# A semaphore and a maximum of its own for each of the two banks of the query-row logits

## The chip, the cores and the metric

The kernel runs on one core of a Trainium2 chip. The metric is the device time of one execution in microseconds (us), the median of several runs; less is better.

## What is computed

The input x is (1, 256, 256, 256): s = 256 positions, i = 256 columns, c = 256 channels. It is group-normalised and layer-normalised; then, for each of the 256 columns i, there is a gated self-attention over the 256 positions with 8 heads of 32, and the result is added to x:

```python
q, k, v = heads(m_norm @ wq.T), heads(m_norm @ wk.T), heads(m_norm @ wv.T)
gate = sigmoid(heads(m_norm @ wg.T + bg))
logits = einsum('bihqd,bihkd->bihqk', q, k) / sqrt(32)
logits = where(pair_mask, logits, -1e9)
attn = softmax(logits, axis=-1)
o = einsum('bihqk,bihkd->bihqd', attn, v) * gate
out = x + (o @ wo.T + bo)
```

## The kernel before

Every engine has an instruction stream of its own, written out by hand, with semaphores between them. After a preamble (weights folded and transposed, group statistics of x in a first pass over it) the 256 columns are worked through as 128 pairs; `over_pairs` unrolls two pairs at each end and runs the rest in a loop of two pairs per turn. Column c = 2 * pair or 2 * pair + 1.

For each column the logits are computed twice. `run_sm` makes them with the queries on the partitions, for the maximum of each row: in unit 0 to 3 the heads `unit` and `unit + 4`, one in each of two PSUM banks (`sm_psum`, banks 2 and 3), 2 matmuls of 256 columns in each. VectorE's `maxes` reads both banks with one reduction, 128x1024 to 128x4, into `neg_max`, and raises `s_max`; the next unit of `run_sm` waits for it, since it writes the same banks. After the fourth unit `run_shift` transposes `neg_max` (it needs `s_max` of all four), VectorE splits it in a high and a low part (`split_shift`, L621 and L623), and ScalarE's queue sends both by DMA into two more rows of the stacked q (`send_shift`, L461). One column later `run_st` computes the logits with the keys on the partitions, the shift included (L849), ScalarE takes the exponential (L453), GpSimd adds the two key halves (L399), and TensorE does the sum over v (`run_weighted`, L864) and the row sums (`run_sums`, L879).

Between the units TensorE has other jobs (`run_job`, L780 to L809): the transposes of the normalised x two pairs ahead (zt), its q and k, v and g of the next pair, and the output projection of the pair before. They use two job banks, which VectorE and ScalarE drain: a high part on ScalarE (L438, L440), the rest on VectorE (zt_lo L630, stage_q and stage_k L634, v L639, out L648). VectorE's other work is the reciprocal of the row sums (L656), the gate (og_raw, L663) and the statistics of x (L601 to L608).

VectorE's order in the first half of a pair is: maximum, drain of k, drain of v, maximum, reciprocal, maximum, drain of v, gate, maximum, split, output. In the second half: reciprocal, maximum, zt_lo, maximum, zt_lo, output, maximum, gate, maximum, drain of q, split, drain of q and k, statistics. TensorE's order around it is: unit of `run_sm`, unit of `run_st`, a job, four times over, then `run_shift`.

GpSimd scales x by the group norm (L350, `scale_x`), shifts it (L356, `shift_x`), subtracts the mean and multiplies by the deviation (L370, L373), adds the output bias to the residual (L379, `add_bo`), adds keys (L399) and normalises (L387, L391). SyncE's queue issues, in one pair: the store (L237), 6 pieces of k (L252), a reciprocal row (L264, rsum_all), 6 pieces of k, the residual (L233, xb), a second reciprocal row, the next x (L230, after `scale_x` has used the buffer), the mask row (L257) after q has been drained, and 12 pieces of q (L244).

Of the kernel before, what the change touches and what calls it, by code (L numbers as in the profile page):

```python
# [7 lines left out]
ALU = mybir.AluOpType  # L8
ACT = mybir.ActivationFunctionType
X = mybir.AxisListType.X  # L10
# [22 lines left out]
def build_msa(nc, x, mask, ln_w, ln_b, wq, wk, wv, wg, bg, wo, bo, out):  # L33
    _, S, I, C = x.shape
    HD = wq.shape[0]
    NQ = S // P
# [20 lines left out]
    with ctx:  # L57
        def sb(name, shape, dt=F32):
            return ctx.enter_context(nc.sbuf_tensor(name, shape, dt))

        def sem(name):
            return ctx.enter_context(nc.semaphore(name))
# [65 lines left out]
        neg_max = sb("neg_max", [P, NQ, NH])  # L128
# [9 lines left out]
        sm_psum = psum[:, 2:4, :]  # L138
# [35 lines left out]
        s_drained = {k: sem(f"s_{k}_drained") for k in KINDS}  # L174
        s_stack = [[sem(f"s_stack{b}_{g}") for g in range(4)] for b in range(2)]
        s_mask_row = [sem(f"s_mask_row{b}") for b in range(2)]
        s_sm = sem("s_sm")
        s_max = sem("s_max")
        s_shift = sem("s_shift")
        s_shift_row = sem("s_shift_row")  # L180
        s_st = sem("s_st")
# [345 lines left out]
        def _(dve):  # L527
# [49 lines left out]
            for g in range(GROUPS):  # L577
                last = nc.vector.bn_aggr(gn_part[:, g, :], gn_stats[:, g, :, :].rearrange("p j s -> p (j s)"))
# [30 lines left out]
                last.then_inc(s_row_stats, 1)  # L609

            def maxes(c, unit):
                dve.wait_ge(s_sm, 4 * c + unit + 1)
                dst = neg_max[:, :, :].rearrange("p q (m g) -> p m q g", g=4)[:, :, :, unit]
                nc.vector.tensor_reduce(dst, sm_psum.rearrange("p h (q k) -> p h q k", q=NQ), X, ALU.max, negate=True)\  # L614
                         .then_inc(s_max, 1)

            def split_shift(c):
                dve.wait_ge(s_filled["m"], c + 1)
# [55 lines left out]
            for unit in range(4):  # L674
                maxes(0, unit)
# [6 lines left out]
            def body(pair, half, par, first, left):  # L682
                c = 2 * pair
                maxes(c + 1, 0)
                if left >= 1:
                    if not first:
                        drain("k", 1, pair + 1, 1 - par)
                    drain("v", 0, pair + 1, 1 - par)
                maxes(c + 1, 1)
                if not first:  # L690
                    reciprocal(c - 1)
# [46 lines left out]
        def _(pe):  # L738
            pe.wait_ge(s_const, 1)
            pe.wait_ge(s_w_folded, 1)  # L740
            for n, name in enumerate("qkvgo"):
                for k in range(NC):
                    for m in range(NM):
                        last = nc.tensor.transpose(psum[:, n, k * HD + m * P:k * HD + (m + 1) * P],
                                                   w_nat[name][:, m, k * P:(k + 1) * P], ident[:, :])
                last.then_inc(s_w_transposed, 1)
            for a in range(MT):
                for q in range(NQ):
                    last = nc.tensor.transpose(psum[:, 5, a * S + q * P:a * S + (q + 1) * P],
                                               mask_bias[:, q, a * P:(a + 1) * P], ident[:, :])  # L750
            last.then_inc(s_w_transposed, 1)
            for m in range(NM):
                last = nc.tensor.matmul(psum[:, 6, m * P:(m + 1) * P], bias["v"][:, m:m + 1].to_broadcast([P, P]),
                                        ident[:, :], start=True, stop=True)
# [58 lines left out]

            def run_shift(c):

                pe.wait_ge(s_max, 4 * c + 4)
                if not (isinstance(c, int) and c < 2):
                    pe.wait_ge(s_rsum, c - 1)
                for q in range(NQ):
                    last = nc.tensor.transpose(m_psum[:, q * P:(q + 1) * P], neg_max[:, q, :], ident[:, :])  # L820
                last.then_inc(s_filled["m"], 1)

            def run_sm(c, col, half, par, unit):

                if not (isinstance(c, int) and c == 0 and unit == 0):
                    pe.wait_ge(s_max, 4 * c + unit)
                if col == 0:

                    for g in ((0,), (1,), (2, 3), ())[unit]:
                        pe.wait_ge(s_stack[par][g], 96 * (half + 1))  # L830
                    if unit == 0:
                        pe.wait_ge(s_mask_row[par], 16 * (half + 1))
                for h in range(2):
                    head = unit + 4 * h
                    for q in range(NQ):
                        last = nc.tensor.matmul(sm_psum[:, h, q * S:(q + 1) * S],  # L836
                                                qs[par][0:ROWS_MAX, head, col * S + q * P:col * S + (q + 1) * P],
                                                ks[par][0:ROWS_MAX, head, col * S:(col + 1) * S], start=True, stop=True)
                last.then_inc(s_sm, 1)

            def run_st(c, col, par, unit):

# [44 lines left out]
            for unit in range(4):  # L887
                run_sm(0, 0, 0, 0, unit)
            run_shift(0)
            for kind, number in [("zt", 0), ("zt", 1), ("q", 0), ("q", 1), ("k", 0), ("k", 1)]:  # L890
                run_job(kind, number, 0, 1, 0)

            def body(pair, half, par, first, left):
                c = 2 * pair
                for unit, (kind, number) in enumerate([("v", 0), ("v", 1), ("g", 0), ("g", 1)]):
                    run_sm(c + 1, 1, half, par, unit)
                    run_st(c, 0, par, unit)
                    if left >= 1:
                        run_job(kind, number, pair, 1, par)
                run_shift(c + 1)  # L900
                if not first:
                    run_job("out", 0, pair, -1, par)
# [6 lines left out]
                if left >= 1:  # L909
                    run_sm(c + 1, 0, next_half, 1 - par, 0)  # L910
# [14 lines left out]
                if left >= 1:  # L925
                    run_shift(c + 1)
# [36 lines left out]
```

## Time and profile before

| | |
|---|---|
| median of 3 runs | 4246.94 us (4246.87 to 4248.51) |
| the profiled execution | 4254.26 us, its span 4252.5 us |
| TensorE matmul busy | 3860.5 us, 91% |
| TensorE weight loads busy | 3217.0 us, 76% |
| GpSimd busy | 3406.5 us, 80% |
| VectorE busy | 3117.6 us, 73% |
| ScalarE busy | 1822.0 us, 43% |
| mean granted TensorE clock | 0.966 of full speed |

The span is the time from the first to the last instruction of the one profiled execution. Busy time is the sum of the durations of an engine's instructions; the idle time before an instruction is put down to what released it. PE is TensorE's matmuls, PEld its weight loads, DVE VectorE, ACT ScalarE, POOL GpSimd, and SPq the DMA queue of SyncE. L614 is line 614 of the kernel.

### The profile page before, as it was taken

What the parts mean: (1) busy time and instruction counts of PE and PEld (TensorE: products, weight loads), DVE (VectorE), ACT (ScalarE), POOL (GpSimd) and SP (SyncE); (2) the same over time, 40 slices, a digit from 0 to 9 for tenths busy, and PEclk for the clock granted to TensorE, in tenths of its full rate; (3) what the DMA queues carried; (4) which work ended last, traced back from release to release, by engine and by line L of the source; (5) the groups of instructions that cost most, each with busy time, mean ns of one, the idle gap of its engine ahead of it and who ended that gap; (6) DMA issues with size and microseconds to landing.
All of it is one profiled execution on the core that took longest, in us unless ns stands there. A gap on an engine that the chain in (4) does not pass through costs nothing.

```text
span 4252.5 us, 104616 instructions
## 1 busy us (share of the span) xinstructions
PE 3860.5 (91%) x36896; PEld 3217.0 (76%) x36896; DVE 3117.6 (73%) x5327; ACT 1822.0 (43%) x2305; POOL 3406.5 (80%) x1937
## 2 busy tenths in 40 slices
PE   0039999999999999999999999999999999999997
PEld 0037888888888888888888888888888888888886
DVE  7946777777777777777777777777777777777775
ACT  0014444444444444444444444444444444444443
POOL 0037888888888888888888888888888888888886
PEclk6569999999999999999999999999999999999998
DMA  7826666666666666667666666666666666666664
GB/s 302 353 68 162 169 184 170 182 170 182 175 177 180 173 182 171 185 168 185 167 185 169 185 169 181 176 178 179 173 182 172 186 169 185 169 184 170 185 165 123
DMA packets 439286, 764.39 MB, mean 180 GB/s; under 512 B 69452, under 2 KB 108492, under 8 KB 437196
## 3 DMA queue, kind: packets, MB, share of 16 engines
q1 hardware_dynamic: 394200, 742.98, 63.2%
q10 hardware_dynamic: 45056, 21.00, 1.8%
q8 instruction: 19, 0.31, 0.0%
q14 instruction: 11, 0.09, 0.0%
HBM read 272.70 MB, written 84.16 MB: 84 GB/s over the span
## 4 chain that ended last, share of the span: by engine, by line
PE 28%; SPq 19%; issue 16%; POOL 14%; DMA 12%; DVE 9%; ACTq 1%; ACT 1%; POOLq 0%; DVEq 0%
SPq L244 11%; PE psum L788 9%; SPq L252 6%; PE psum L836 6%; PE psum L849 5%; DMA rsum_all<-rsum_rows 5%; DMA qs<-shift 4%; POOL key_sums L399 4%; POOL xn L356 3%; PE psum L809 3%; PE psum L799 2%; POOL og L387 2%; POOL og_lo L391 2%; DMA xs<-in_x_dram 2%; POOL xn L350 2%
## 5 line engine op out<-in xcount | busy, mean ns | idle before, releaser
L614 DVE TENSOR_REDUCE neg_max<-psum 128x4 f32<-128x1024 f32 x1024 | 1251.1, 1222 | 150.6 <-PE psum L836 131.5
L453 ACT ACTIVATE probs<-psum 128x1024 f32<-128x1024 f32 x1024 | 1048.3, 1024 | 677.6 <-PE psum L849 676.6
L399 POOL TENSOR_TENSOR key_sums<-probs 128x1024 f32<-128x1024 f32 x512 | 1220.7, 2394 | 24.9 <-ACT probs L453 22.3
L836 PE MATMUL psum<-ks,qs 97*128 97x256 f32 x4096 | 697.6, 293 | 68.0 <-DVE neg_max L614 59.5
L849 PE MATMUL psum<-qs,ks 99*128 99x256 f32 x4096 | 682.2, 289 | 40.7 <-DMA qs<-shift 34.8
L836 PEld LDWEIGHTS psum<-ks,qs 97*128 97x128 f32 x4096 | 576.1, 190 | 162.1 <-DVE neg_max L614 125.2
L849 PEld LDWEIGHTS psum<-qs,ks 99*128 99x128 f32 x4096 | 560.2, 190 | 87.8 <-DMA qs<-shift 61.6
L469 ACT ACTIVATE og_hi<-og 128x512 fp32r<-128x512 f32 x256 | 161.7, 632 | 1031.5 <-POOL og L387 1031.5
L864 PE MATMUL psum<-probs,v 128*32 128x256 f32 x8192 | 496.8, 383 | 1.2 <-issue 1.2
L379 POOL TENSOR_TENSOR xb<-xb,bo_row 128x1024 f32<-128x1024 f32 x128 | 307.6, 2403 | 224.1 <-DMA xb<-in_x_dram 224.1
L391 POOL TENSOR_TENSOR og_lo<-og,og_hi 128x512 fp32r<-128x512 f32 x256 | 327.7, 1280 | 189.9 <-ACT og_hi L469 189.9
L656 DVE RECIPROCAL rsum<-psum 128x128 f32<-128x128 f32 x256 | 244.1, 953 | 247.1 <-PE psum L879 247.1
L387 POOL TENSOR_TENSOR og<-og_raw,rsum_all 128x512 f32<-128x512 f32 x256 | 329.6, 1287 | 89.8 <-DMA rsum_all<-rsum_rows 84.8
L601 DVE BATCH_NORM_STATS2 row_stats<-xn 128x6 f32<-128x256 f32 x512 | 180.0, 414 | 286.5 <-POOL xn L356 286.5
L864 PEld LDWEIGHTS psum<-probs,v 128*32 128x32 f32 x8192 | 240.2, 110 | 198.0 <-issue 49.4
L350 POOL TENSOR_TENSOR xn<-xt,gn_scale_row 128x1024 f32<-128x1024 f32 x128 | 307.0, 2398 | 32.6 <-PE psum L780 31.3
L809 PE MATMUL psum<-w_hi_o,og_hi 128*128 128x256 f32 x1024 | 312.5, 305 | 8.6 <-POOL og_lo L391 7.5
L356 POOL TENSOR_TENSOR xn<-xn,gn_shift_row 128x1024 f32<-128x1024 f32 x128 | 305.4, 2386 | 0.2
L799 PE MATMUL psum<-w_lo_v,zt_hi 128*128 128x256 f32 x1024 | 290.0, 283 | 0.0
L799 PE MATMUL psum<-w_hi_v,zt_lo 128*128 128x256 f32 x1024 | 289.3, 283 | 0.0
L799 PE MATMUL psum<-w_hi_v,zt_hi 128*128 128x256 f32 x1024 | 288.3, 282 | 0.1
L634 DVE SCALAR_TENSOR_TENSOR stage_k<-psum,bias_k,stage_k 128x512 fp32r<-128x512 f32 x256 | 191.2, 747 | 131.9 <-ACT stage_k L440 131.9
(127 smaller groups left out, 8112.1 us busy)
## 6 DMA issues: line engine op xcount, KB each, us to landing
qs<-stage_q SPq DMA_DIRECT2D x1536, 128.0 KB, 2.4
ks<-stage_k SPq DMA_DIRECT2D x1536, 128.0 KB, 3.0
xs<-in_x_dram SPq DMA_DIRECT2D x16, 4096.0 KB, 12.3
xt<-in_x_dram SPq DMA_DIRECT2D x128, 512.0 KB, 4.1
xb<-in_x_dram SPq DMA_DIRECT2D x128, 512.0 KB, 3.6
rsum_all<-rsum_rows SPq DMA_DIRECT2D x256, 256.0 KB, 3.0
out_dram<-xb SPq DMA_DIRECT2D x128, 512.0 KB, 2.9
rsum_rows<-rsum ACTq DMA_DIRECT2D x256, 64.0 KB, 2.3
```

What stands on the lines that cost most here:

```text
L244: sp.dma_start(dst.bitcast(F32), stage["q", part][32 * g:32 * g + 32, :, :].bitcast(F32))\
L356: nc.gpsimd.tensor_tensor(xn[:, :, :], xn[:, :, :], shifts, ALU.add).then_inc(s_affine, 1)
L387: nc.gpsimd.tensor_tensor(og[:, :, :], og_raw[:, :, :], rsum_all[:, b], ALU.mult).then_inc(s_og, 1)
L391: nc.gpsimd.tensor_tensor(ogt[b][1][:, :, :], og[:, :, :], ogt[b][0][:, :, :].bitcast(F32), ALU.subtract)\
L399: nc.gpsimd.tensor_tensor(key_sums[:, m, :, :], probs[:, m, 0, :, :], probs[:, m, 1, :, :], ALU.add)\
L453: nc.scalar.activation(probs[:, unit // 2, unit % 2, :, :].rearrange("p g q -> p (g q)"), st_psum.rearrange("p b n -> p (b n)"), ACT.Exp). ...
L614: nc.vector.tensor_reduce(dst, sm_psum.rearrange("p h (q k) -> p h q k", q=NQ), X, ALU.max, negate=True)\
L799: last = nc.tensor.matmul(ps[:, q * HD:(q + 1) * HD], lhs, w[:, c, :], start=(n == 0), stop=(n == 5))
L809: last = nc.tensor.matmul(ps[:, q * C:(q + 1) * C], ogt[number][a][:, m, q * P:(q + 1) * P], w[:, m, :], start=(n == 0), stop=(n == 5))
L836: last = nc.tensor.matmul(sm_psum[:, h, q * S:(q + 1) * S], qs[par][0:ROWS_MAX, head, col * S + q * P:col * S + (q + 1) * P], ks[par][0:RO ...
L849: last = nc.tensor.matmul(st_psum[:, g // 2, (g % 2) * S:(g % 2 + 1) * S], ks[par][0:ROWS_ALL, 4 * m + g, col * S + k * P:col * S + (k + 1 ...
L864: last = nc.tensor.matmul(o_psum[32 * g:32 * g + 32, m * S:(m + 1) * S], vt[par][:, col, k, h:h + HEAD_DIM], probs[:, m, k, g, :], start=( ...
```

## The change

The semaphores `s_sm` (logits ready) and `s_max` (maximum taken) become pairs, one for each bank. `maxes` takes the maximum of each bank with a reduction of its own, 128x512 to 128x2, each behind its own wait. `run_sm` waits ahead of each bank's two matmuls for that bank's maximum of the unit before, and raises that bank's semaphore after them; `run_shift` waits for both.

```diff
-        s_sm = sem("s_sm")
-        s_max = sem("s_max")
+        s_sm = [sem(f"s_sm{h}") for h in range(2)]
+        s_max = [sem(f"s_max{h}") for h in range(2)]
...
             def maxes(c, unit):
-                dve.wait_ge(s_sm, 4 * c + unit + 1)
-                dst = neg_max[:, :, :].rearrange("p q (m g) -> p m q g", g=4)[:, :, :, unit]
-                nc.vector.tensor_reduce(dst, sm_psum.rearrange("p h (q k) -> p h q k", q=NQ), X, ALU.max, negate=True)\
-                         .then_inc(s_max, 1)
+
+                for h in range(2):
+                    dve.wait_ge(s_sm[h], 4 * c + unit + 1)
+                    nc.vector.tensor_reduce(neg_max[:, :, unit + 4 * h], sm_psum[:, h, :].rearrange("p (q k) -> p q k", q=NQ),
+                                            X, ALU.max, negate=True).then_inc(s_max[h], 1)
...
             def run_shift(c):
 
-                pe.wait_ge(s_max, 4 * c + 4)
+                pe.wait_ge(s_max[0], 4 * c + 4)
+                pe.wait_ge(s_max[1], 4 * c + 4)
...
             def run_sm(c, col, half, par, unit):
 
-                if not (isinstance(c, int) and c == 0 and unit == 0):
-                    pe.wait_ge(s_max, 4 * c + unit)
...
                 for h in range(2):
                     head = unit + 4 * h
+                    if not (isinstance(c, int) and c == 0 and unit == 0):
+                        pe.wait_ge(s_max[h], 4 * c + unit)
                     for q in range(NQ):
                         last = nc.tensor.matmul(sm_psum[:, h, q * S:(q + 1) * S],
...
-                last.then_inc(s_sm, 1)
+                    last.then_inc(s_sm[h], 1)
```

On VectorE, at the start of the loop's first pair, the instructions stood so before (the wait is in brackets):

```order
L612 REGISTER_ALU
L614 TENSOR_REDUCE neg_max<-psum 128x2x2 [waits s_sm]
L633 ISA
L634 SCALAR_TENSOR_TENSOR stage_k_67<-psum,bias_k,stage_k_66 128x512 [waits s_k_hi]
L638 REGISTER_ALU
L639 TENSOR_TENSOR v<-psum,bv_row 128x512 [waits s_v_filled]
L612 REGISTER_ALU
L614 TENSOR_REDUCE neg_max<-psum 128x2x2 [waits s_sm]
```

and now:

```order
L614 REGISTER_ALU
L615 TENSOR_REDUCE neg_max<-psum 128x2 [waits s_sm0]
L615 TENSOR_REDUCE neg_max<-psum 128x2 [waits s_sm1]
L634 ISA
L635 SCALAR_TENSOR_TENSOR stage_k_67<-psum,bias_k,stage_k_66 128x512 [waits s_k_hi]
L639 REGISTER_ALU
L640 TENSOR_TENSOR v<-psum,bv_row 128x512 [waits s_v_filled]
L614 REGISTER_ALU
```

Each maximum has become two reductions in a row, with one register instruction ahead of both as before.

On TensorE, at the second unit of the same pair, before:

```order
L826 REGISTER_ALU
L836 MATMUL psum<-ks_52,qs_50 128x256 [waits s_max]
L836 MATMUL psum<-ks_52,qs_50 128x256 x3
L845 REGISTER_ALU
L849 MATMUL psum<-qs_50,ks_52 128x256 [waits s_exp]
```

and now:

```order
L836 REGISTER_ALU
L838 MATMUL psum<-ks_52,qs_50 128x256 [waits s_max0]
L838 MATMUL psum<-ks_52,qs_50 128x256
L838 MATMUL psum<-ks_52,qs_50 128x256 [waits s_max1]
L838 MATMUL psum<-ks_52,qs_50 128x256
L847 REGISTER_ALU
L851 MATMUL psum<-qs_50,ks_52 128x256 [waits s_exp]
```

The same four matmuls stand there in the same order; the third now waits as well.

## Rows read from the trace of the kernel before

**Rows 1.** The page: busy us (share of the span) xinstructions of each engine.

```profile
PE 3860.5 (91%) x36896; PEld 3217.0 (76%) x36896; DVE 3117.6 (73%) x5327; ACT 1822.0 (43%) x2305; POOL 3406.5 (80%) x1937
```

**Rows 2.** Waits of SyncE's DMA queue, 400 to 4200 us: total, times, longest.

```profile
SPq L230 <- POOL xn L350: 690.9, 122, 6.3
SPq L264 <- DMA rsum_rows<-rsum: 486.8, 124, 5.1
SPq L257 <- DVE stage_q L634: 41.5, 55, 6.6
```

**Rows 3.** Timeline of SyncE's queue: start us, us, engine, line, what.

```profile
2029.32 0.38 SPq L230 DMA_DIRECT2D xt<-in_x_dram  x1
2030.74 0.76 SPq L257 DMA_DIRECT2D ks<-mask_rows  x1
...
2049.80 0.39 SPq L233 DMA_DIRECT2D xb<-in_x_dram  x1
...
2060.87 0.38 SPq L230 DMA_DIRECT2D xt<-in_x_dram  x1
```

**Rows 4.** Timeline of GpSimd; in brackets the idle time before and its releaser.

```profile
2001.43 2.39 POOL L356 TENSOR_TENSOR xn<-xn,gn_shift_row 128x1024 f32<-128x1024 f32 x1
...
2053.56 2.41 POOL L379 TENSOR_TENSOR xb<-xb,bo_row 128x1024 f32<-128x1024 f32 x1 [2.24 <-DMA xb<-in_x_dram]
...
2058.27 2.40 POOL L350 TENSOR_TENSOR xn<-xt,gn_scale_row 128x1024 f32<-128x1024 f32 x1
```

**Rows 5.** Timeline of VectorE, the second drain of q.

```profile
2029.82 0.73 DVE L634 SCALAR_TENSOR_TENSOR stage_q<-psum,bias_q,stage_q 128x512 fp32r<-128x512 f32 x1
```

**Rows 6.** Timeline of VectorE, first half of the pair.

```profile
2005.60 1.20 DVE L614 TENSOR_REDUCE neg_max<-psum 128x4 f32<-128x1024 f32 x1
...
2009.09 0.95 DVE L656 RECIPROCAL rsum<-psum 128x128 f32<-128x128 f32 x1
2010.02 1.23 DVE L614 TENSOR_REDUCE neg_max<-psum 128x4 f32<-128x1024 f32 x1
2011.16 0.68 DVE L639 TENSOR_TENSOR v<-psum,bv_row 128x512 f32<-128x512 f32 x1
...
2012.37 1.23 DVE L614 TENSOR_REDUCE neg_max<-psum 128x4 f32<-128x1024 f32 x1
2014.55 0.41 DVE L621 CAST shift<-psum 8x256 fp32r<-8x256 f32 x1 [0.95 <-PE psum L820]
2015.00 0.41 DVE L623 TENSOR_TENSOR shift<-psum,shift 8x256 fp32r<-8x256 f32 x1
```

**Rows 7.** Waits of the weight loads, 400 to 4200 us: total, times, longest.

```profile
PEld psum L836 <- DVE neg_max L614: 109.8, 225, 1.3
...
PEld psum L849 <- DMA qs<-shift: 61.0, 115, 1.3
```

**Rows 8.** Timeline of TensorE's loads and matmuls, first half of the pair.

```profile
2006.85 0.53 PEld L836 LDWEIGHTS psum<-ks,qs 97*128 97x128 f32 x4 [0.87 <-DVE neg_max L614]
...
2007.31 0.55 PEld L849 LDWEIGHTS psum<-qs,ks 99*128 99x128 f32 x4
...
2013.81 0.08 PEld L820 LDWEIGHTS psum<-ident,neg_max 128*8 128x8 f32 x1
2014.04 0.38 PE L820 MATMUL psum<-ident,neg_max 128*8 128x128 f32 x2
```

**Rows 9.** Chain of waits: start us, us, what; an unstalled and a stalled unit.

```profile
2011.85 0.48 PE psum L836 x4
...
2026.17 0.64 PE psum L836 x4
```

**Rows 10.** Timeline of VectorE, second half of the pair.

```profile
2021.38 0.69 DVE L630 TENSOR_TENSOR zt_lo<-psum,zt_hi 128x512 fp32r<-128x512 f32 x1
2022.28 1.23 DVE L614 TENSOR_REDUCE neg_max<-psum 128x4 f32<-128x1024 f32 x1 [0.21 <-PE psum L836]
...
2024.80 1.22 DVE L614 TENSOR_REDUCE neg_max<-psum 128x4 f32<-128x1024 f32 x1
```

## Prediction, written before the changed kernel was run

> **What bounds the kernel now.** I read the busy shares first, then the queues' and engines' waits, then two pairs of columns in the timeline, 2001 to 2061 us. No engine is full: TensorE is busy 91% of the span and GpSimd 80% [rows 1]. So the bound must be a circle through several queues, and SyncE's waits show one [rows 2]: SP waits for GpSimd's scaled x (L350), for a stored row (L264), and 55 times, 41.5 us in all, for VectorE's second piece of q (L257 behind L634). Without the longest, 6.6 us, that is 34.9 us over 54 waits, 0.65 each, in some 124 pairs: nearly every second pair.
>
> In the timeline of SP and GpSimd [rows 3, 4] the circle closes. SP issues the next x at 2029.32 and the mask row at 2030.74, then works through 12 pieces of q, a store, 12 pieces of k and one reciprocal row without waiting, issues the residual at 2049.80, and GpSimd, which has idled for it, adds the bias at 2053.56, sums keys and scales x from 2058.27 to 2060.67. That scale releases SP's next x at 2060.87: 31.55 us, one pair. TensorE enters this circle in one place alone: the mask row waits until VectorE has drained q at 2030.55 [rows 5]. Between SP's end at 2029.70 and 2030.74 stand 1.04 us, some 0.8 of them this wait. TensorE and VectorE in turn start from GpSimd's shifted x (L356), whose end, 2003.82, lets VectorE's statistics run and after them the first maximum at 2005.60 [rows 4, 6]. So what counts is the path inside a pair, from the first maximum to the end of q, 2005.60 to 2030.55. A shorter path shortens the pairs in which SP waits, until their 0.65 us is used up; everything else is SP's and GpSimd's.
>
> On that path TensorE waits for the maximum 109.8 us in its loads and for the shift row's DMA 61.0 [rows 7]. In a pair the order is: four maxima on a VectorE that hardly rests, the transposes of the maxima, the split, the DMA, then TensorE again.
>
> **The change, part by part.** *Two reductions for one.* A reduction of 1024 columns takes 1.22 us, and the next instruction starts 1.14 after it (10.02 to 11.16). One of 512 columns is not in this trace. The 512-column operation at 11.16 takes 0.68, the next starts 0.60 after it: 11.16 plus two such, one behind the other, gives the 12.37 of the next maximum [rows 6]. I take 0.605 as the pitch of a half, 0.69 as its length: two cost 1.21 instead of 1.14, e = 0.07 more of VectorE for each maximum. The bounds: e = 0 if only columns cost, and e = 0.23 if the halves don't overlap anything (2 x 0.685 less 1.14). 1024 times 0.07 is 72 us of VectorE, and almost none of it shows by itself, because it lies beside TensorE's work; it shows where VectorE holds TensorE, which is at the transposes.
>
> *First maximum, first half of the pair.* Before, the loads of the second unit start at 2006.85, 0.05 after the maximum's end, and the loads behind them at 2007.31 [rows 8]. After, the first bank is free at 2005.60 + 0.69 and its two matmuls run while VectorE reads the other; the second bank is free at 2005.60 + 0.61 + 0.69 = 2006.90, its loads start at 2006.95, and two matmuls instead of four stand behind them: the next loads come at 2007.17. TensorE gains 0.14.
>
> *The next three maxima.* Here VectorE is the longer chain. It leaves the reciprocal at 9.09 + 0.95 - 0.08 = 2009.96, had 0.06 of slack against TensorE at 10.02, and now comes 2 x 0.07 later, at 10.10. The last maximum then starts at 10.10 + 1.21 + 0.60 + 0.61 = 2012.52 instead of 12.37, ends at 13.82, and the transposes' load can start at 13.87; before it started at 13.81, in front of a matmul at 14.04 [rows 8]. After a stalled load the first matmul takes some 0.10 more, so I put the transposes at 13.97, with the split (L621) 0.07 earlier than at 14.55. In general this first step is 4e - 0.35 us, never under the -0.14 by which TensorE itself comes earlier. The 0.14 is half given back; the split, the shift row's DMA and TensorE's restart behind it move by -0.07.
>
> *Second half of the pair.* VectorE has room here. The maximum at 22.28 waits for all four matmuls; with its own semaphore it can start 0.24 sooner, but is free only at 21.38 + 0.69 - 0.08 = 2021.99. So it starts at 22.00, the next one (24.80 before) at about 24.65 after the drains between them, and that ends at 25.95 [rows 10]. Before, TensorE's last unit stood behind the maximum's end at 26.02: the chain of waits gives such a unit 0.64, an unstalled one 0.48 [rows 9]. After, its first bank is free at 25.34 and the second before its own loads come: 0.16 gained, for any e up to 0.23. The unit before it gains nothing in this pair, as the output job behind it waits for zt_lo (L630), which hangs on ScalarE, not on the maximum; 0.10 at most where a pair differs.
>
> *The rest.* TensorE's added waits for semaphores long raised I cost at nothing: no instruction is added to its queue, the waits ride on matmuls, and the loads behind them are already queued ahead of the array. If that cover were gone, each would cost the 0.10 of a restarted load, 8 in a pair. GpSimd, ScalarE and SP get no other instruction; ScalarE's tanh behind og_raw comes up to 0.14 later and keeps room before the shift row. Behind the second reduction's wait stand VectorE's drains of k and v, which have slack. Ahead of the loop and in the last pairs nothing counts.
>
> *Sum.* Path -0.07 - 0.16 = -0.23 us in a pair. 54 waits of 0.65 each lose 0.23: 12.4, say 13 us. The profiled execution of 4254.26 us (span 4252.5) would be 4241; it lies 7.3 above the median of the runs, 4246.94, from which I get **4234 us**. About 0.2%, 8.5 us, is what a measurement can tell here from no change.
>
> **The rivals.**
> - *The halves don't overlap each other.* Then e = 0.68 + 0.60 - 1.14 = 0.14, the first step becomes 0.56 - 0.35 = +0.21, and the pair's path is +0.05: 3 us more, 4250. For it: no row has two reductions in a row. Against it: every neighbour in the rows overlaps by 0.08, semaphores on each of them [rows 6]. Chance 0.17. The Trainium skill, Advanced Engine Details and Errata, "The Read-Write Bubble", says that reads of SBUF and PSUM are pipelined within an instruction but not between two, and asks for tiles of 512 or 1024 elements. By that rule splitting can only lose at VectorE; the rows agree that each instruction pays something, 0.07 us, and disagree that none of it overlaps.
> - *Slower: a serial wait between the halves.* If the second reduction looks at its semaphore only when the first has ended, it starts 0.04 after it, as the shift row's second part does, which waits for the first (15.00 behind 14.55 + 0.41) [rows 6]; with nothing overlapped on either side e is 0.18 to 0.23. At e = 0.20 the first step is +0.45 and the path +0.29. Pairs that wait pay it whole (54 x 0.29 = 16 us), the others once their slack of some 0.3 us is gone: +16 to +25, about 4267. It decides from e = 0.16 on, where the loss passes 8.5 us. Chance 0.13.
> - *Nothing moves.* SP and GpSimd carry their circle alone; the x load's timing or the residual's DMA fills what the q wait leaves, or irregular transfers swallow 0.2 us. 4247. For it: the waits are only 41.5 us in 4252, and every pair's transfers vary by tenths. Chance 0.15.
> - *More than I count.* The 0.10 at the fifth or sixth unit comes in too and e is nearer 0.05, so the path is -0.35 or more: 19 to 34.9 us, the whole of the waits, down to 4212. Chance 0.10.
> - That the change doesn't do what it says is excluded by the instruction order: two reductions, each with its own wait, and a wait ahead of each bank's matmuls.
>
> **How the numbers follow.** My forecast, -9 to -19 us, has 0.45; the others as given. Faster by over 0.2%: 0.45 + 0.10 = 0.55. Within: 0.17 + 0.15 = 0.32. Slower: 0.13. The range leaves out the slower rival and the far part of the largest gain: 4218 (-29) to 4255 (+8), where the second case with its e a little higher still lies.
>
> **What would show it.** Right: 2048 reductions of about 0.69 us; the second starting 0.61 after the first; VectorE's reductions busy 2 x 0.69 - 1.22 = 0.16 us more each, 160 us in all (overlaps count twice); TensorE's waits for the maximum well under 109.8; the transposes' load now ending a wait for the maximum; SP's wait for q near 29 instead of 41.5 us; SP's x load still released by L350. Wrong: a pitch of 0.68 or more between the halves, a last maximum that ends later than 1.6 us after its unit's matmuls, or SP's wait for q unchanged or grown. If TensorE's waits fall and the time doesn't, the circle of SP and GpSimd was the whole bound.

## The result and the profile after

The changed kernel takes 4234.53 us, median of 6 runs (4229.43 to 4239.23); the kernel before 4247.86 (6 runs, 4246.87 to 4253.01). The ratio is 0.9967, 95% interval 0.9954 to 0.9979: 13.3 us faster. The profiled execution took 4232.33, its span 4230.5. In the changed kernel the lines moved by one or two: L615 is the reductions, L838 the matmuls of `run_sm`, L851 those of `run_st`, L822 the transposes, L635 the drain of q.

The page, busy us and share of each engine, and the group of the reductions (mean ns of one behind the bar):

```profile
PE 3866.6 (91%) x36896; PEld 3226.7 (76%) x36896; DVE 3157.8 (75%) x6351; ACT 1822.5 (43%) x2305; POOL 3409.4 (81%) x1937
...
L615 DVE TENSOR_REDUCE neg_max<-psum 128x2 f32<-128x512 f32 x2048 | 1301.8, 678 | 58.6 <-PE psum L838 43.0 <-issue 14.2
```

2048 reductions of 0.678 us are there. They keep VectorE busy 1301.8 us, where the 1024 of before took 1251.1: 0.05 us more for each maximum.

Waits of SyncE's queue, 400 to 4200 us (total, times, longest), against [rows 2]:

```profile
SPq L230 <- POOL xn L350: 692.0, 121, 6.3
SPq L264 <- DMA rsum_rows<-rsum: 497.8, 125, 11.1
SPq L257 <- DVE stage_q L635: 30.3, 42, 6.1
```

Waits of TensorE's weight loads in the same stretch, against [rows 7]:

```profile
PEld psum L838 <- DVE neg_max L615: 70.3, 208, 0.8
...
PEld psum L851 <- DMA qs<-shift: 58.3, 113, 1.3
...
PEld psum L822 <- DVE neg_max L615: 1.0, 1, 1.0
```

and, for the joint of the circle at which GpSimd takes the residual, its wait in the same stretch (215.9 us in 124 times before):

```profile
POOL xb L379 <- DMA xb<-in_x_dram: 211.4, 124, 3.2
```

SP's wait for q fell from 41.5 to 30.3 us, TensorE's for the maximum from 109.8 to 70.3. Between the first matmul of unit 64 and that of unit 992 lie 3556.3 us before and 3547.2 after. Only 9 of the 22 us between the two profiled spans are in the loop; 6.7 us lie ahead of unit 64 and 6.2 behind the start of unit 992, and they are looked at under "The ends of the program".

A pair of the changed kernel, of the same kind as the one of before: VectorE's timeline (x2 is both halves together), against [rows 6]:

```profile
1993.27 1.26 DVE L615 TENSOR_REDUCE neg_max<-psum 128x2 f32<-128x512 f32 x2
...
1996.90 0.95 DVE L657 RECIPROCAL rsum<-psum 128x128 f32<-128x128 f32 x1
1997.76 1.22 DVE L615 TENSOR_REDUCE neg_max<-psum 128x2 f32<-128x512 f32 x2
...
2000.09 1.28 DVE L615 TENSOR_REDUCE neg_max<-psum 128x2 f32<-128x512 f32 x2
2002.19 0.41 DVE L622 CAST shift<-psum 8x256 fp32r<-8x256 f32 x1 [0.82 <-PE psum L822]
```

and the weight loads, against [rows 8]:

```profile
1993.98 0.30 PEld L838 LDWEIGHTS psum<-ks,qs 97*128 97x128 f32 x2 [0.37 <-DVE neg_max L615]
1994.58 0.30 PEld L838 LDWEIGHTS psum<-ks,qs 97*128 97x128 f32 x2 [0.30 <-DVE neg_max L615]
1994.96 0.54 PEld L851 LDWEIGHTS psum<-qs,ks 99*128 99x128 f32 x4
...
2001.45 0.08 PEld L822 LDWEIGHTS psum<-ident,neg_max 128*8 128x8 f32 x1
```

The first bank is loaded 0.71 us after the maximum's start, the second 1.31 after it, where one load stood 1.25 after it before. The loads of the keys' unit behind it (L851, `run_st`) come 1.69 after it, against 1.71. They wait for an exponential of ScalarE that ends at 1993.89 + 1.02 = 1994.91,

```profile
1993.89 1.02 ACT L453 ACTIVATE probs<-psum 128x1024 f32<-128x1024 f32 x1
```

and start 0.05 behind it, as in every one of the 55 pairs of this kind that were averaged below. So most of the 0.14 us is not gained here. The transposes' load at 2001.45 stands 0.08 behind the last maximum's end (2000.09 + 1.28), and no idle time is put down to that wait.

The loop has two kinds of pair, which take turns. The table averages such times over the 110 pairs 8 to 117 of each trace, counted from the end of the shifted x (L356); the pair above is of the second kind:

| us against before | first kind | second kind |
|---|---|---|
| third unit of `run_sm` starts | -0.17 | -0.04 |
| fourth maximum ends | +0.10 | +0.10 |
| split of the shift row (CAST) | -0.115 | -0.045 |
| q drained | -0.27 | -0.24 |
| SP's time between x load and mask row | -0.09 | -0.12 |

### The profile page after: what moved, and what is told of

Same layout as the page of the kernel before. It is cut to its first block, busy times and chain, and to the rows that moved or that the text cites. A ratio compares the mean times of both kernels' runs of the same rounds, so it can differ in the third digit from the quotient of the medians.

```text
span 4230.5 us, 105520 instructions
## 1 busy us (share of the span) xinstructions
PE 3866.6 (91%) x36896; PEld 3226.7 (76%) x36896; DVE 3157.8 (75%) x6351; ACT 1822.5 (43%) x2305; POOL 3409.4 (81%) x1937
## 4 chain that ended last, share of the span: by engine, by line
SPq 24%; PE 19%; issue 18%; POOL 17%; DMA 12%; DVE 8%; ACTq 1%; ACT 1%; POOLq 0%; DVEq 0%
SPq L244 13%; SPq L252 7%; DMA rsum_all<-rsum_rows 6%; PE psum L789 6%; POOL key_sums L399 5%; PE psum L851 4%; PE psum L838 4%; DMA qs<-shift 4%; POOL xn L356 3%; POOL xn L350 3%; POOL og L387 3%; POOL og_lo L391 3%; DMA xs<-in_x_dram 2%; PE psum L810 2%; SPq L257 2%
## 5 line engine op out<-in xcount | busy, mean ns | idle before, releaser
L615 DVE TENSOR_REDUCE neg_max<-psum 128x2 f32<-128x512 f32 x2048 | 1301.8, 678 | 58.6 <-PE psum L838 43.0
L453 ACT ACTIVATE probs<-psum 128x1024 f32<-128x1024 f32 x1024 | 1048.9, 1024 | 660.1 <-PE psum L851 658.9
L838 PE MATMUL psum<-ks,qs 97*128 97x256 f32 x4096 | 705.4, 290 | 38.8 <-DVE neg_max L615 14.0
L851 PE MATMUL psum<-qs,ks 99*128 99x256 f32 x4096 | 688.4, 290 | 38.5 <-DMA qs<-shift 30.7
L838 PEld LDWEIGHTS psum<-ks,qs 97*128 97x128 f32 x4096 | 599.2, 190 | 122.1 <-DVE neg_max L615 74.4
L851 PEld LDWEIGHTS psum<-qs,ks 99*128 99x128 f32 x4096 | 558.1, 190 | 89.9 <-DMA qs<-shift 59.3
L810 PE MATMUL psum<-w_hi_o,og_hi 128*128 128x256 f32 x1024 | 311.5, 304 | 11.8 <-POOL og_lo L391 7.6
L356 POOL TENSOR_TENSOR xn<-xn,gn_shift_row 128x1024 f32<-128x1024 f32 x128 | 305.9, 2390 | 0.2
L649 DVE SCALAR_TENSOR_TENSOR xb<-psum,keep,xb 128x256 f32<-128x256 f32 x512 | 224.2, 479 | 90.8 <-PE psum L810 85.9
L635 DVE SCALAR_TENSOR_TENSOR stage_k<-psum,bias_k,stage_k 128x512 fp32r<-128x512 f32 x256 | 191.1, 746 | 131.5 <-ACT stage_k L440 131.5
```

What stands on the lines that cost most here:

```text
L356: nc.gpsimd.tensor_tensor(xn[:, :, :], xn[:, :, :], shifts, ALU.add).then_inc(s_affine, 1)
L453: nc.scalar.activation(probs[:, unit // 2, unit % 2, :, :].rearrange("p g q -> p (g q)"), st_psum.rearrange("p b n -> p (b n)"), ACT.Exp). ...
L615: nc.vector.tensor_reduce(neg_max[:, :, unit + 4 * h], sm_psum[:, h, :].rearrange("p (q k) -> p q k", q=NQ), X, ALU.max, negate=True).then ...
L838: last = nc.tensor.matmul(sm_psum[:, h, q * S:(q + 1) * S], qs[par][0:ROWS_MAX, head, col * S + q * P:col * S + (q + 1) * P], ks[par][0:RO ...
L851: last = nc.tensor.matmul(st_psum[:, g // 2, (g % 2) * S:(g % 2 + 1) * S], ks[par][0:ROWS_ALL, 4 * m + g, col * S + k * P:col * S + (k + 1 ...
```

## The experiments

The experiments ran on three chips: e1 to e4 on one, e5 to e8 on another, e9 to c12 on a third. The kernel before differs among chips, so a time is read against the kernel before on its own chip, by the ratio.

### Which of the two semaphores brings it

**e1, two reductions, one semaphore each way.** Diff against the changed kernel (in `run_sm` and `run_shift` as before the change):

```diff
-                for h in range(2):
-                    dve.wait_ge(s_sm[h], 4 * c + unit + 1)
-                    nc.vector.tensor_reduce(neg_max[:, :, unit + 4 * h], sm_psum[:, h, :].rearrange("p (q k) -> p q k", q=NQ),
-                                            X, ALU.max, negate=True).then_inc(s_max[h], 1)
+                dve.wait_ge(s_sm, 4 * c + unit + 1)
+                for h in range(2):
+                    last = nc.vector.tensor_reduce(neg_max[:, :, unit + 4 * h], sm_psum[:, h, :].rearrange("p (q k) -> p q k", q=NQ),
+                                                   X, ALU.max, negate=True)
+                last.then_inc(s_max, 1)
```

> Two reductions for each maximum, but one semaphore each way, as before. My theory (the path from the first maximum to the end of q counts, 54 waits of SyncE pass it on): VectorE's extra 0.06 us per maximum delays TensorE's second unit by 0.06 and its last unit by 0.10 to 0.15, nothing is given back: path +0.2 us, 11 to 17 us slower than before, about 4259 to 4265. Rival A (VectorE's extra work is hidden everywhere, the circle of SyncE and GpSimd is all): 4248, no change. Rival B (the shorter reductions alone bring the gain, whatever the semaphores): 4234.

Measured: 4257.91 against 4242.38, ratio 1.0039 (1.0026 to 1.0052). SP's waits for q:

```profile
SPq L257 <- DVE stage_q L636: 64.3, 87, 6.8
```

The two reductions alone cost 15.5 us, within the 11 to 17 that were expected; the path to the end of q is 0.39 and 0.29 us longer in the two kinds of pair, where 0.2 was expected. Rivals A and B fall.

**e2, each bank released by itself, started together.** As the changed kernel, with the one semaphore `s_sm` raised after four matmuls:

```diff
-                for h in range(2):
-                    dve.wait_ge(s_sm[h], 4 * c + unit + 1)
+                dve.wait_ge(s_sm, 4 * c + unit + 1)
+                for h in range(2):
...
-                    last.then_inc(s_sm[h], 1)
+                last.then_inc(s_sm, 1)
```

> Two reductions, both started by the last of the four matmuls, but each releases its bank's matmuls by itself. My theory: the second unit still gains 0.14, the transposes about 0.07, the last unit about 0.10, as TensorE is held by the release, hardly by the start: path -0.17 us, some 9 us faster than before, 4236 to 4242. Rival C (the gain comes from VectorE's earlier start): about as slow as with one semaphore each way, over 4250.

Measured: 4233.05, ratio 0.9979 (0.9971 to 0.9988): 9.3 us faster than before on its chip, where some 9 were expected. The path is 0.15 and 0.175 shorter. SP's waits for q:

```profile
SPq L257 <- DVE stage_q L635: 37.9, 52, 6.6
```

**e3, each bank started by itself, released together.** The opposite half (TensorE waits for the one `s_max` ahead of each unit, as before the change):

```diff
-                                            X, ALU.max, negate=True).then_inc(s_max[h], 1)
+                                                   X, ALU.max, negate=True)
+                last.then_inc(s_max, 1)
```

> Two reductions, the first started by its own bank's matmuls, but TensorE's next unit waits for both. My theory: the second unit comes 0.06 later, the last unit 0 to 0.15 earlier because the fifth to seventh maxima run earlier: path within 0.1 of before, 4242 to 4252. Rival C: 4237 or less.

Measured: 4245.34, ratio 1.0010 (1.0002 to 1.0019), within the expected times; the path is 0.20 and 0.005 longer, the first of which is more than the 0.1 expected. SP's waits for q:

```profile
SPq L257 <- DVE stage_q L636: 51.6, 73, 6.4
```

The release by bank is worth 24.9 us against e1, the start by bank 12.6. The two overlap: with the 15.5 us that the reductions cost they would add up to 22 us of gain, and the whole change gives 13.3 and 14.7 (on two other chips). The release alone gives 9.3 of it. Rival C falls.

### How much VectorE may cost

**e4, four reductions for each maximum.**

```diff
+                    for q in range(NQ):
+                        last = nc.vector.tensor_reduce(neg_max[:, q:q + 1, unit + 4 * h],
+                                                       sm_psum[:, h, q * S:(q + 1) * S].rearrange("p (q k) -> p q k", q=1),
+                                                       X, ALU.max, negate=True)
+                    last.then_inc(s_max[h], 1)
```

> The changed kernel with two reductions of 256 columns for each bank: its semaphores, but VectorE pays e = 0.18 us instead of 0.06 for each maximum. My theory (first step 4e - 0.35): the transposes of the maxima come 0.37 later than before the change, the second half still gives 0.16 back, path +0.21: 11 to 20 us slower than before, 4259 to 4268, and the transposes' load waits for the maximum in most pairs. Rival A: 4234 to 4238, as the changed kernel.

Measured: 4240.42, ratio 0.9995 (0.9987 to 1.0004). My 11 to 20 us were wrong. The page's group of the reductions gives e = 0.18:

```profile
L616 DVE TENSOR_REDUCE neg_max<-psum 128x1 f32<-128x256 f32 x4096 | 1437.0, 417 | 58.3 <-PE psum L841 42.6 <-issue 14.0
```

(1437.0 less 1251.1, by 1024). The fourth maximum ends 0.61 later and the split comes 0.26 and 0.29 later, not 0.37; the end of q is 0.225 later in the first kind but only 0.05 in the second. Of the second kind's 0.29 the shift row's landing takes up 0.09 and the second half gives 0.15 back. SP's wait for q grew by 12.8 us all the same (54.3, 77 times). So at a price of 0.18 per maximum the change is worth nothing that can be told from no change (0.9987 to 1.0004); the break-even of e = 0.13 that follows from 4e - 0.35 - 0.16 = 0 was too low.

### Whether the circle accounts for the loop

For the ten profiles of kernels that leave SyncE's order alone I took the loop (unit 64 to unit 992) and, from the timelines of SP and GpSimd, four parts of the circle, summed over the loop's pairs. All are differences in us to the first profile of the kernel before. The chips are numbered in the order of their first use:

| kernel (chip) | loop | SP between x load and mask | residual, issue to use | issues of q and k | GpSimd, bias to scale | sum of parts |
|---|---|---|---|---|---|---|
| after (1) | -9.1 | -11.9 | +2.0 | -0.5 | +1.3 | -9.2 |
| e1 (2) | +4.8 | +20.5 | -12.1 | -3.8 | +0.3 | +4.8 |
| e2 (2) | -17.1 | -4.6 | -11.8 | -1.5 | +0.8 | -17.2 |
| e3 (2) | -4.2 | +8.5 | -12.9 | -1.2 | +0.6 | -5.0 |
| e4 (2) | -2.2 | +9.4 | -11.6 | -0.3 | +0.2 | -2.3 |
| e7 (3) | -7.9 | -4.4 | -1.6 | -3.2 | +0.8 | -8.4 |
| e8 (3) | +24.6 | +27.3 | -1.7 | -1.0 | 0.0 | +24.6 |
| before again, c11 (4) | -1.8 | -1.9 | 0.0 | -0.2 | 0.0 | -2.1 |
| after again, c12 (4) | -12.3 | -9.7 | -1.2 | -3.2 | +0.7 | -13.4 |

The parts give the loop's time within 1.1 us in every row. That alone proves no circle: each part starts where the last one ends, so their sum is a pair's time whatever bounds it. What shows the circle are its joints. In each of the ten profiles GpSimd waits for the residual 123 or 124 times in some 124 pairs, and SP for GpSimd's scale 121 or 122 times; the next x is issued 0.20 to 0.31 us behind that scale's end, and between the starts of GpSimd's bias and scale always lie 4.7 us. And the table shows where the kernels differ: on one chip, between c11 and c12, -7.8 of -10.5 us are in the part with the wait for q; between e7 and e8, also on one chip, 31.7 of 32.5. The second chip's residual lands sooner by 12 us in all, which is why its kernels are read against their own before. Of that chip there is no profile of the kernel before; its median is 5.5 us below the first chip's, which with 12 us from the landing would put its part for q some 6 us above the first profile's. Measured from there, e1, e2, e3 and e4 stand at +14, -11, +2 and +3, and were timed at +15.5, -9.3, +3.0 and -2.0.

### The ends of the program

**e7, bank by bank in the loop only; e8, at the ends only.** In the other part both waits stand ahead of each unit and of both reductions:

```diff
+                by_bank = not isinstance(c, int)
+                if not by_bank:
+                    dve.wait_ge(s_sm[1], 4 * c + unit + 1)
...
+                if not by_bank and not (isinstance(c, int) and c == 0 and unit == 0):
+                    pe.wait_ge(s_max[0], 4 * c + unit)
+                    pe.wait_ge(s_max[1], 4 * c + unit)
```

(e8 has `by_bank = isinstance(c, int)`.)

> The changed kernel, but in the unrolled pairs at both ends (and the first column) both waits stand ahead of each unit, so that only the loop goes bank by bank. Clock theory (the loop gives some 10 us, and the two ends some 10 more in the profiles because TensorE's granted clock falls less often there): 8 to 14 us less than with two reductions and one semaphore each way, plus its 18 us of loop loss regained, so 0 to 0.2% faster than before, and low-clock stretches at the start as before. Rival F (all of it is in the loop): as the changed kernel, 0.3% faster than before.

> The opposite: bank by bank at the two ends only, whole units in the loop. Clock theory: loop as with two reductions and one semaphore each way (+18 us), ends 5 to 10 us shorter: 0.2 to 0.3% slower than before, the first unit of the loop 4 to 6 us earlier than in the kernel before, and a granted clock of 1.00 from 312 to 344 us. Rival F: 0.39% slower, as with two reductions and one semaphore each way.

Measured: e7 4242.98 against 4252.40, ratio 0.9970 (0.9958 to 0.9982); e8 4267.39, ratio 1.0034 (1.0022 to 1.0046). The loop alone brings what the whole change brings, so the ends are worth nothing that was measured. The clock theory put e7 at 0 to 0.2% faster and e8 at 0.2 to 0.3% slower: e7's 0.30% speaks against it, while e8's interval holds both theories, and its granted clock from 312 to 344 us is the 1.00 that the clock theory asked for. SP's wait for q in e7:

```profile
SPq L257 <- DVE stage_q L638: 38.9, 48, 6.7
```

That is only 2.6 us below the first profile of the kernel before, though e7 gains as much as the change (e8: 71.4 us in 87 times). In the table e7's part with this wait gives -4.4 of -7.9 us, and the issues of q and k give -3.2. There is no profile of the kernel before on e7's chip, so how much of e7's 9.4 us came through the wait for q stays open. Whether the clock at the start belongs to a kernel is for the two controls.

**c11 and c12, the two kernels again.**

> The kernel before once more, for a profile on the chip of the others. If the time between the first loop unit and the last differs from the first profile, it should do so by SyncE's wait for q and by the residual's landing; at the start a granted clock under 0.9 from 312 to 344 us if the early low-clock stretches belong to this kernel, 1.00 if they were chance.

> The changed kernel once more. My theory and the first result: 0.2 to 0.45% faster than before, SyncE's wait for q near 30 us, a granted clock of 1.00 from 312 to 344 us. If the gain was chance of one chip: within 0.1% of before.

Measured: c11 4247.22 in its one run; c12 4234.98 against 4249.72, ratio 0.9962 (0.9948 to 0.9975). Their SP waits for q, c11 first:

```profile
SPq L257 <- DVE stage_q L634: 40.8, 60, 6.6
```

```profile
SPq L257 <- DVE stage_q L635: 31.1, 46, 6.5
```

Busy time and granted clock (PEclk, behind the engines) of the first pairs: the kernel before in its first profile,

```profile
312.00:344.00 32.00, 27.52 (x239) 23.08 (x240) 17.01 (x22) 11.70 (x14) 21.27 (x11) 0.84 0.51 138
```

the same kernel in c11,

```profile
312.00:344.00 32.00, 26.81 (x265) 21.94 (x264) 21.57 (x41) 13.45 (x17) 23.09 (x13) 1.00 0.65 170
```

and the changed kernel in c12:

```profile
312.00:344.00 32.00, 28.05 (x260) 23.30 (x261) 21.45 (x47) 13.59 (x17) 24.01 (x13) 0.95 0.61 161
```

The kernel before is seen with 0.84 and with 1.00 there, so the low-clock stretches at the start differ between executions of one kernel (1.00 is 2.4 GHz; 0.84 is that with stretches at 1.2 GHz in it, in pairs where TensorE was busy 27.5 of 32 us). The changed kernel has 0.95, where 1.00 was expected. The two profiled executions on this chip are 10.8 us apart and their loops 10.5: the 13 us that the first pair of profiles had ahead of the loop and behind it are not there again. The path to the end of q is 0.18 and 0.20 us shorter here.

### Whether the gain grows when the circle is shortened

**e5 and e6, the residual loaded 6 pieces of k earlier,** in the kernel before and in the changed one:

```diff
-                if left >= 1:
-                    stack_k(pair + 1, 1 - par, (2, 3))
-
                 sp.wait_ge(s_stored[par], 16 * half + 1)
                 load_residual(pair, half, par)
+                if left >= 1:
+                    stack_k(pair + 1, 1 - par, (2, 3))
```

> The kernel before, with the residual's load 6 pieces of k earlier in SyncE's queue. Circle theory (a pair's time in the loop is SyncE's issues from mask row to residual, the residual's landing, GpSimd to the end of its scale, and SyncE's wait for q): the residual is issued 4.1 us earlier, GpSimd's 1.7 us of idling for it in a pair goes, and TensorE with its own waits becomes the bound, at 29.9 to 30.2 us a pair instead of 30.7: 60 to 100 us faster than before. Rival (TensorE is the bound already, the circle is just in step with it): within 10 us of before.

> The changed kernel with the same earlier residual. Circle theory: with TensorE as the bound, the 0.24 us by which the change shortens the path inside a pair are no longer capped by SyncE's waits for q and come in every pair: 20 to 30 us faster than the kernel before with the early residual. Rival D (the change is worth 13 us whatever the bound): 10 to 15 us faster than that one. Rival E (SyncE or GpSimd is then the bound anyhow): the two are equal.

Measured: 4471.64, ratio 1.0520 (1.0492 to 1.0547), and 4338.06, ratio 1.0186 (1.0171 to 1.0201). Both expectations were wrong: 219 us slower instead of 60 to 100 faster, and the change is worth 133.6 us there. The timeline of e5 shows the issues of a pair:

```profile
2035.79 1.30 ACTq L461 DMA_DIRECT2D qs<-shift  x2
...
2035.90 0.45 SPq L233 DMA_DIRECT2D xb<-in_x_dram  x1
```

and its waits, 400 to 4200 us:

```profile
PEld psum L849 <- DMA qs<-shift: 275.7, 116, 4.4
...
SPq L257 <- DVE stage_q L634: 266.3, 118, 2.9
```

The residual (512 KB) is issued beside the two shift rows (8 KB each); TensorE waits 275.7 us for them instead of 61.0, and SP then waits 266.3 for q. SP waits for q in 118 pairs instead of 55, so the path is now in the circle of nearly every pair, with the shift row's landing as its worst part. In e6 these are 233.3 and 235.2. The residual is issued 0.1 to 0.4 us behind the first shift row here, and 3.3 to 4.6 us behind it in the kernel before; that it holds up the rows is read from these times and the waits, and no run takes the 6 pieces of k, which moved with it, apart from it.

The change is worth ten times as much there, nearly all of it in one kind of pair: its path to the end of q shrinks by 2.1 us, the other's by 0.13. In that kind TensorE waits 2.96 us for the shift row in e5 and 1.99 in e6, and its granted clock over a pair is 0.96 in e5 and 0.99 in e6, where it is 1.00 in the kernel before. The first 1000 us of the loop, e5 first (the granted clock is the third number from the end):

```profile
400.00:1400.00 1000.00, 936.05 (x8912) 791.44 (x8911) 709.31 (x1146) 444.68 (x556) 826.50 (x466) 0.98 0.65 168
```

```profile
400.00:1400.00 1000.00, 953.08 (x9313) 808.21 (x9312) 749.03 (x1454) 462.92 (x582) 860.09 (x485) 1.00 0.67 175
```

So a part of the 133.6 us is TensorE's clock, which fell in pairs where TensorE stood still longer; why the shift row lands sooner in e6 is open.

**e9 and e10, the next x loaded behind the pieces of q,** in the kernel before and in the changed one:

```diff
-                if left >= 4:
-                    sp.wait_ge(s_affine, 2 * pair + 7)
-                    load_x(pair + 4)
                 if left >= 2:
...
                     stack_q(pair + 2, par)
+                if left >= 4:
+                    sp.wait_ge(s_affine, 2 * pair + 7)
+                    load_x(pair + 4)
```

> The kernel before, with SyncE's load of the next x behind the mask row and the 12 pieces of q instead of ahead of them, so that these no longer stand behind its wait for GpSimd's scale. Circle theory: the circle from scale to x load to q is cut, what stays is the longer one over two pairs, shifted x, path to the end of q (26.8 us), mask row to the next but one shifted x (33.5 us): 60.4 us for two pairs instead of 61.3, 30 to 55 us faster than before, as nothing is moved beside the shift row's DMA. Rival G (as with the early residual, transfers that meet others cost more than the wait that goes): slower than before.

> The changed kernel with the late x load. Circle theory: the path of 0.25 us is in the circle over two pairs and is no longer capped: 13 to 18 us faster than the kernel before with the late x load. Rival E (GpSimd or SyncE alone sets it): the two are equal within 5 us.

Measured: 4386.82, ratio 1.0330 (1.0316 to 1.0344), and 4372.14, ratio 1.0275 (1.0256 to 1.0295). Rival G holds: slower. SP's wait for q in e9:

```profile
SPq L257 <- DVE stage_q L634: 766.2, 120, 8.0
```

Its wait for the scale is gone, and beside the 434.5 us for the stored row all of SP's waiting is now for q. But from mask row to residual a pair takes 1.7 us longer: the store is issued 0.7 later behind the x load, and the first six pieces of k take 5.0 instead of 4.1 us. By this reading the circle over two pairs got longer than the one that was cut; no further run tests it. The second expectation held by the medians: the change is worth 14.7 us there (13 to 18), with e10's five runs spread over 20 us (4355.98 to 4376.00).

## Why the forecast held, and which of its steps did not

**What bounds the kernel.** Right, as the joints of the circle and the place of the differences show. How much of a gain goes through the wait for q is less even than I had it: 11.2 us of it in the first pair of profiles, 9.7 in the second, 2.6 in e7. That I could use the circle to make the kernel faster was wrong twice; the prediction did not rest on that.

**The price of a reduction.** Taken at e = 0.07; the page gives 0.05, the timeline 1.28 for two against 1.22 to 1.23. The halves overlap each other by 0.08 as their neighbours do, so the rival without overlap and the slower one fall. The Trainium skill's page Advanced Engine Details and Errata, "The Read-Write Bubble", says that accesses to memory are not pipelined between instructions. The rows agree that splitting costs VectorE something, 0.05 us for each maximum, and disagree that nothing overlaps; the time came back on TensorE. I had written that the reductions' busy time would grow by 160 us since overlaps count twice. They don't: it grew by 51, and VectorE's as a whole by 40. From the prediction's own terms (54 waits, path 4e - 0.51) the slower rival passes 8.5 us at e = 0.17, not 0.16, which changes nothing here.

**The first maximum, 0.14 gained.** Half right. 0.17 in one kind of pair, 0.04 in the other, where the keys' unit behind it waits for ScalarE's exponential, a wait that has no term in the sum.

**The next three maxima.** This step failed, though its sum was met. I let the last maximum start 0.15 and end 0.22 later, and the transposes' load wait for it. It starts 0.04 and ends 0.10 later, as the third maximum, behind the reciprocal, costs nothing more (1.22 for its two halves), and the transposes' load waits for it once in 3800 us. What takes the gain back is the exponential and, in the first kind of pair, 0.05 at the third unit's second bank. The split moved by -0.115 and -0.045 where I had -0.07, so 4e - 0.35, -0.11 at e = 0.06, came near them by luck, and with e4's 0.18 it gave 0.37 for a measured 0.26 to 0.29.

**The second half, 0.16.** Right at the last unit: from the start of the unit before it to its own last matmul TensorE gains 0.12 and 0.18 in the two kinds, the same in the first profile of the change, e7 and c12. Between the split and the end of q it is 0.157 and 0.19 in the first profile but 0.06 and 0.15 in c12, where the first unit that needs the shift row comes 0.08 and 0.05 later behind the split; that the row's landing could take a part back stood nowhere in the sum.

**The rivals.** "Nothing moves" falls by the time and by the loop's 9 to 10 us; "more than I count" by the path, which never shortens by 0.35, and by the 13 to 15 us. **The sum.** -0.23 forecast, -0.27 and -0.24 measured, -0.18 and -0.20 in the second pair of profiles; 12.4 us of SP's waits forecast, 11.2 and 9.7 measured. Time: 13 us forecast, 13.3 and 14.7 measured. So close a hit has luck in it: terms that were off by 0.05 to 0.1 us offset each other, and the parts of the circle that the sum left alone moved by up to 3 us from one profile to the next.

## What to carry to other kernels

When no engine is full, look for the circle through the queues. Check at each of its joints that the one who starts there had waited for the one before in nearly every turn, and see in which part several kernels differ; that the parts add up proves nothing. A gain on an engine arrives in the time only as far as some queue waits for it. Here splitting a reduction by bank paid through the earlier release of the banks more than through the earlier start. Before moving a transfer to shorten a queue, look at which small transfer on the critical path it will then meet.

## What the runs showed of the hardware that was not expected

- Two half reductions right behind the reciprocal take 1.22 us together, elsewhere 1.26 to 1.28 (rows above): the first of the two takes 0.63 us there instead of 0.68. Why is open.
- With a 512 KB load issued 0.1 to 0.4 us behind the first of two 8 KB ones, TensorE waited 275.7 us for these in a run, against 61.0 (e5), and its mean granted clock was 0.944 instead of 0.966.
- TensorE's granted clock from 312 to 344 us was 0.84 in one execution and 1.00 in another of the same kernel, and unit 60 of `run_sm` came 3.8 us earlier in the second.
- The residual's landing differed by 12 us over the loop between two chips, 0.1 us a pair (table of parts).
